# Latents kept in SBUF, and each head pair's keys, queries and values made one pair ahead

## The edit

The first stage now makes only the latents (kept in SBUF for all tokens), the rotary part of the keys, and keys, queries and values of the first pair (values of the first two pairs). The query weights are laid out as 128 columns a head: 64 of the content part, 32 of the rotary part, and the same 32 swapped; on the way out of PSUM one VectorE multiply with a table (ones, cos, cos, -sin, sin) gives 128 rows, and the keys carry the rotary part in both groups of 32 rows, so the score matmul sums them over 128 rows. The keys, queries and values of pair p+1 are made during the attention of pair p ("sides": 24 a pair, 40 where values are due, 216 in all), in PSUM banks 6 and 7, and VectorE takes them out. There is one set of accumulators; VectorE copies it to SBUF, and GpSimd multiplies by the reciprocal. The value matmuls run three units behind the scores and not two, with six probability buffers and not four. The feed-forward weights are loaded during the last pair, and the first loads of the feed-forward stage are issued during its chunks 1 and 2.

```diff
-def a1_order(NC):
+def first_order(NC):
     order = [("T", 0, t) for t in range(4)]
     for c in range(NC):
-        order += [("LAT", c, i) for i in range(4)]
-        order += [("KR", c, 0)]
-        order += [("K", c, i) for i in range(8)]
-        order += [("V", c, i) for i in range(8)]
-        order += [("Q", c, i) for i in range(8)]
-        if c + 1 < NC:
-            order += [("T", c + 1, t) for t in range(4)]
-        order += [("QR", c, i) for i in range(8)]
+        turn = [[("T", c + 1, t)] if c + 1 < NC else [] for t in range(4)]
+        order += [("LAT", c, i) for i in range(4)] + [("KR", c, 0)] + turn[0] + turn[1]
+        order += [("K", c, 0)] + turn[2] + [("Q", c, 0)] + turn[3] + [("Q", c, 1), ("V", c, 0), ("V", c, 1)]
     return order
+def pair_sides(NC, p):
+    if p + 1 >= NP:
+        return {}
+    todo = []
+    for c in range(NC):
+        todo += [("K", c, 0), ("Q", c, 0), ("Q", c, 1)]
+        if p % 2:
+            todo += [("V", c, 0), ("V", c, 1)]
+    spots = [(c, 3) for c in range(NC)] * 2
+    more = [(c, u) for c in range(1, NC) for u in range(6, 4 * c + 4, 2)]
+    n = len(todo) - len(spots)
+    spots += [more[(2 * i + 1) * len(more) // (2 * n)] for i in range(n)]
+    sides = {}
+    for spot, unit in zip(sorted(spots), todo):
+        sides.setdefault(spot, []).append(unit)
+    return sides
...
-    kD = dscr("kD", [NP, 128, S])
-    qD = dscr("qD", [NP, 128, S])
-    qrD = dscr("qrD", [4, 128, S])
-    krD = dscr("krD", [32, S])
-    vD = dscr("vD", [NP, 128, nt * 192])
...
+                for dst in (KB[0][0][96:128, cs], KB[0][1][64:96, cs], KB[0][1][96:128, cs]):
+                    e.dma_start(out=dst, in_=KB[0][0][64:96, cs]).then_inc(sem["kr_cp0"], 16)
+            for h in range(2):
+                for r in (64, 96):
+                    e.dma_start(out=KB[1][h][r:r + 32, 0:S], in_=KB[0][0][64:96, 0:S]).then_inc(sem["kr_cp1"], 16)
...
+            for n in range(NPC):
+                p, c = divmod(n, NC)
+                e.wait_ge(sem["atn_sb"], 2 * (n + 1))
+                e.dma_start(out=aD[p, :, c * 512:c * 512 + 512], in_=atn[n % 2][:]
+                            ).then_inc(sem["atn_st%d" % (n % 2)], 16)
+                if p == NP - 1 and 1 <= c <= 2:
+                    if c == 1:
+                        e.wait_ge(sem["pv_ps"], GP * (NP - 1))
+                    for b in range(2):
+                        e.wait_ge(sem["atn_st%d" % b], 16 * len(range(b, n, 2)))
+                    ffn_loads(0, c - 1, aD, xv)
+            e.wait_ge(sem["pv_ps"], G)
+            for b in range(2):
+                e.wait_ge(sem["atn_st%d" % b], 16 * len(range(b, NPC, 2)))
             ffn_moves(0, aD, xv, x2v)
...
+            def keys(b, p, c):
+                for k in range(2):
+                    ins = e.matmul(bank(b), W["wuk"][:, k * 1024 + p * 128:k * 1024 + p * 128 + 128],
+                                   ckv[:, k * S + c * 512:k * S + c * 512 + 512], start=(k == 0), stop=(k == 1))
+                return ins
+            def queries(b, hd, c):
+                for k in range(2):
+                    ins = e.matmul(bank(b), W["wuq"][:, k * 2048 + hd * 128:k * 2048 + hd * 128 + 128],
+                                   cq[:, k * S + c * 512:k * S + c * 512 + 512], start=(k == 0), stop=(k == 1))
+                return ins
+            def vals(b, q, c, hf):
+                for t in range(2):
+                    for k in range(2):
+                        o = k * S + (c * 4 + hf * 2 + t) * 128
+                        ins = e.matmul(bank(b, t * 256, t * 256 + 256), ckv[:, o:o + 128],
+                                       W["wuv"][:, k * 1024 + q * 256:k * 1024 + q * 256 + 256],
+                                       start=(t == 0 and k == 0), stop=(t == 1 and k == 1))
+                return ins
...
                 take(b)
-            e.wait_ge(sem["kr_ld"], 64)
-            for g in range(G + 2):
+            side = 0
+            for g in range(G + LAG):
                 if g < G:
                     p, c, u, nk = A2U[g]
                     s = p % 2
                     if u == 0 and p == 0:
-                        e.wait_ge(sem["first_ld%d" % c], 7 * 16)
-                    elif u == 0 and c == 0:
-                        e.wait_ge(sem["pair_ld%d" % s], 7 * 16 * ((p + 1) // 2))
+                        e.wait_ge(sem["k0_sb"], c + 1)
+                        e.wait_ge(sem["q0_sb"], 2 * (c + 1))
+                        e.wait_ge(sem["kr_cp0"], 48 * NC)
+                    elif u == 0:
+                        e.wait_ge(sem["k_sb"], (p - 1) * NC + c + 1)
+                        e.wait_ge(sem["q_sb"], 2 * ((p - 1) * NC + c + 1))
+                        if p == 1 and c == 0:
+                            e.wait_ge(sem["kr_cp1"], 64)
                     if g >= 2:
                         e.wait_ge(sem["ex_sb"], g - 1)
                     o = max(0, u - 4 * c) * 128
@@ -609,18 +612,35 @@
                         ins = e.matmul(bank((g % 2) * 2 + h, o, 512), KB[s][h][:, u * 128:u * 128 + 128],
                                        QB[s][h][:, c * 512 + o:c * 512 + 512], start=True, stop=True)
                     ins.then_inc(sem["sc_ps"], 1)
-                if g >= 2:
-                    p, c, u, nk = A2U[g - 2]
-                    s = p % 2
+                    for kind, cc, i in SIDES[p].get((c, u), []):
+                        b = 6 + side % 2
+                        side += 1
+                        take(b)
+                        if kind == "K":
+                            keys(b, p + 1, cc).then_inc(sem["k_ps"], 1)
+                            drained[b] = ("k_sb", p * NC + cc + 1)
+                        elif kind == "Q":
+                            queries(b, 2 * (p + 1) + i, cc).then_inc(sem["q_ps"], 1)
+                            drained[b] = ("q_sb", 2 * (p * NC + cc) + i + 1)
+                        else:
+                            vals(b, (p + 1) // 2, cc, i).then_inc(sem["v_ps"], 1)
+                            drained[b] = ("v_sb", 2 * (p // 2 * NC + cc) + i + 1)
+                if g >= LAG:
+                    p, c, u, nk = A2U[g - LAG]
                     n = p * NC + c
-                    e.wait_ge(sem["pt_rdy"], g - 1)
-                    if u == 0 and n >= 2:
-                        e.wait_ge(sem["atn_sb"], 2 * (n - 1))
+                    e.wait_ge(sem["pt_rdy"], g - LAG + 1)
+                    if u == 0:
+                        if p < 2:
+                            e.wait_ge(sem["v0_sb"], 2 * (c + 1))
+                        else:
+                            e.wait_ge(sem["v_sb"], 2 * ((p // 2 - 1) * NC + c + 1))
+                        if n:
+                            e.wait_ge(sem["acc_sb"], n)
                     o = max(0, u - 4 * c) * 128
+                    vo = u * 384 + (p % 2) * 192
                     for h in range(2):
-                        ins = e.matmul(bank(4 + (n % 2) * 2 + h, o, 512),
-                                       VB[s][:, u * 192 + h * 64:u * 192 + h * 64 + 128],
-                                       pt[(g - 2) % 4][:, h * 512 + o:h * 512 + 512],
+                        ins = e.matmul(bank(4 + h, o, 512), VB[p // 2 % 2][:, vo + h * 64:vo + h * 64 + 128],
+                                       pt[(g - LAG) % 6][:, h * 512 + o:h * 512 + 512],
                                        start=(u == 0), stop=(u == nk - 1))
                     ins.then_inc(sem["pv_ps"], 1)
...
+            for g in range(G + LAG + 2):
                 if g < G:
                     p, c, u, nk = A2U[g]
                     o = max(0, u - 4 * c) * 128
                     e.wait_ge(sem["sc_ps"], g + 1)
-                    if g >= 4:
-                        e.wait_ge(sem["pv_ps"], g - 3)
-                    e.activation(out=pt[g % 4][:].rearrange("p (h j) -> p h j", h=2)[:, :, o:512],
+                    if g >= 6:
+                        e.wait_ge(sem["pv_ps"], g - 5)
+                    e.activation(out=pt[g % 6][:].rearrange("p (h j) -> p h j", h=2)[:, :, o:512],
                                  in_=psum[:, (g % 2) * 1024:(g % 2) * 1024 + 1024]
                                  .rearrange("p (h j) -> p h j", h=2)[:, :, o:512],
                                  func=AF.Exp, scale=SCL_MLA).then_inc(sem["ex_sb"], 1)
-                if g - 2 in ends:
-                    n = ends[g - 2]
-                    e.wait_ge(sem["pv_ps"], g - 1)
-                    if n >= 2:
-                        e.wait_ge(sem["atn_sb"], 2 * (n - 1))
-                    b0 = 4 + (n % 2) * 2
-                    e.activation(out=lnd[n % 2][0:64, :], in_=bank(b0, 0, 512, 64, 128), func=AF.Ln)
-                    e.activation(out=lnd[n % 2][64:128, :], in_=bank(b0 + 1, 0, 512, 0, 64),
+                if g - LAG - 1 in ENDS:
+                    n = ENDS[g - LAG - 1]
+                    e.wait_ge(sem["acc_sb"], n + 1)
+                    if n:
+                        e.wait_ge(sem["atn_sb"], 2 * n)
```

(145 more changed lines are left out.)

251 lines of the change are left out of this document (83 added, 168 removed).

## The computation

```python
def _L0_attn_a_ref(x, W_DQ, W_UQ, W_QR, W_DKV, W_UK, W_UV, W_KR, W_O):
    D_MODEL, N_HEADS = (1024, 16)          # D_H 64, D_HR 32, D_LATENT 256
    c_q = x @ W_DQ
    Qc = (c_q @ W_UQ).reshape(B, S, N_HEADS, D_H).transpose(0, 2, 1, 3)
    Qr = rope((c_q @ W_QR).reshape(B, S, N_HEADS, D_HR).transpose(0, 2, 1, 3))
    c_kv = x @ W_DKV
    Kc = (c_kv @ W_UK).reshape(B, S, N_HEADS, D_H).transpose(0, 2, 1, 3)
    Kr = rope((x @ W_KR)[:, None, :, :])   # one for all heads
    V = (c_kv @ W_UV).reshape(B, S, N_HEADS, D_H).transpose(0, 2, 1, 3)
    scores = jnp.einsum('bhqd,bhkd->bhqk', concat(Qc, Qr), concat(Kc, Kr))
    scores = jnp.where(causal, jnp.clip(scores, -80.0, 80.0), -jnp.inf)
    weights = jax.nn.softmax(scores / jnp.sqrt(jnp.float32(d_qk)), axis=-1)
    return jnp.einsum('bhqk,bhkd->bhqd', weights, V) @ W_O
```

## The kernel as it stood

| what | us |
|---|---|
| median of 3 runs | 3347.42 (3346.31 to 3349.7) |
| profiled execution, its own time | 3347.77 |
| its span, slowest core | 3346.2 (cores 3325.8 to 3346.2) |
| TensorE busy | 2912.6 (87%) |
| ScalarE busy | 2086.1 (62%) |
| VectorE busy | 1615.7 (48%) |
| GpSimd busy | 612.0 (18%) |
| read from and written to HBM | 162.46 MB, 84.15 MB |

### Profiler output for the unedited kernel

How to read it: one execution, slowest core, us unless ns; L and a number is a source line. 1 busy time by engine, 2 the same in 40 slices (tenths; PEclk the granted TensorE clock), 3 DMA queues, 4 the chain that set the end, 5 groups by cost and what they waited for, 6 DMA issues and landing times.

```text
span 3346.2 us, 52016 instructions; the slowest of 8 cores (3325.8 to 3346.2 us)
## 1 busy us (share of the span) xinstructions
PE 2912.6 (87%) x14624; PEld 1184.8 (35%) x14624; DVE 1615.7 (48%) x3504; ACT 2086.1 (62%) x2708; POOL 612.0 (18%) x937
## 2 busy tenths in 40 slices
PE   5697888888888888888699996899999999689999
PEld 2243222222222222222244443334444443234444
DVE  3363444444444444444344453366666665335443
ACT  2365889888889898889345544245555554334455
POOL 3241000000000000000122222023333222344441
PEclk9898999898989898999799998899999998599999
DMA  9987120202020202000333323011111101213231
GB/s 180 234 276 183 44 57 7 57 7 59 6 59 6 59 6 59 6 9 6 113 73 114 120 82 117 26 39 33 36 37 31 37 19 39 85 39 114 88 114 76
DMA packets 136606, 230.31 MB, mean 69 GB/s; under 512 B 44112, under 2 KB 101456, under 8 KB 133072
## 3 DMA queue, kind: packets, MB, share of 16 engines
q1 hardware_dynamic: 130576, 207.19, 19.9%
q0 software_dynamic: 5760, 19.79, 3.4%
HBM read 162.46 MB, written 84.15 MB: 74 GB/s over the span
## 4 chain that ended last, share of the span: by engine, by line
PE 58%; ACT 22%; DVE 8%; issue 7%; DMA 2%; SPq 2%; POOL 1%; ACTq 0%; DVEq 0%; POOLq 0%
ACT pt L890 18%; PE psum L643 7%; PE psum L676 7%; PE psum L666 7%; PE psum L621 5%; PE psum L609 4%; PE psum L743 3%; PE psum L724 3%; PE psum L808 3%; PE psum L733 2%; PE psum L769 2%; PE psum L765 2%; PE psum L655 2%; PE psum L787 2%; PE psum L791 2%
## 5 line engine op out<-in xcount | busy, mean ns | idle before, releaser
L890 ACT ACTIVATE pt<-psum 128x1024 bf16<-128x1024 f32 (+3 forms) x1152 | 1040.0, 952 | 179.2 <-PE psum L609 173.3
L609 PE MATMUL psum<-QB,KB 96*128 96x512 bf16 (+3 forms) x2304 | 688.6, 381 | 146.4 <-ACT pt L890 126.6
L621 PE MATMUL psum<-pt,VB 128*128 128x512 bf16 (+3 forms) x2304 | 687.4, 381 | 72.1 <-DVE pt L1079 37.6
L1072 DVE TENSOR_SCALAR pt<-pt 128x1024 bf16<-128x1024 bf16 x896 | 377.8, 427 | 527.5 <-ACT pt L890 525.8
L930 ACT ACTIVATE hid<-psum,b_s 128x512 bf16<-128x512 f32 x512 | 350.6, 690 | 341.3 <-PE psum L666 332.2
L1253 POOL TENSOR_TENSOR ve<-mv,cst_s 128x1 f32<-128x1 f32 x128 | 57.1, 446 | 2044.2 <-DVE mv L1010 2044.2
L1182 DVE TENSOR_REDUCE mx<-psum 128x1 f32<-128x384 f32 (+2 forms) x512 | 255.0, 539 | 232.0 <-PE psum L769 213.1
L609 PEld LDWEIGHTS psum<-QB,KB 96*128 96x128 bf16 x2304 | 191.5, 101 | 486.1 <-issue 428.8
L621 PEld LDWEIGHTS psum<-pt,VB 128*128 128x128 bf16 x2304 | 179.2, 100 | 479.4 <-issue 438.5
L992 ACT ACTIVATE pc<-psum 128x1024 bf16<-128x1024 f32 (+2 forms) x192 | 190.5, 992 | 200.3 <-PE psum L791 200.3
L666 PE MATMUL psum<-pl,W_v 128*128 128x512 bf16 x1024 | 304.2, 379 | 2.2 <-DVE pl L1126 2.2
(11 more groups left out here) (115 smaller groups left out, 3416.3 us busy)
## 6 DMA issues: line engine op xcount, KB each, us to landing
xa<-x SPq DMA_DIRECT2D x32, 512.0 KB, 8.3
att<-aD SPq DMA_DIRECT2D x16, 1024.0 KB, 6.0
xr<-x SPq DMA_DIRECT2D x32, 512.0 KB, 6.9
x2D<-xr SPq DMA_DIRECT2D x32, 512.0 KB, 2.8
xc<-x2D SPq DMA_DIRECT2D x32, 512.0 KB, 4.0
xr<-x2D SPq DMA_DIRECT2D x32, 512.0 KB, 6.9
out<-xr SPq DMA_DIRECT2D x32, 512.0 KB, 2.7
vD<-vst SPq DMA_DIRECT2D x32, 384.0 KB, 6.1
```

What stands on the lines that cost most here:

```text
L609: ins = e.matmul(bank((g % 2) * 2 + h, o, 512), KB[s][h][:, u * 128:u * 128 + 128], QB[s][h][:, c * 512 + o:c * 512 + 512], start=True, st ...
L621: ins = e.matmul(bank(4 + (n % 2) * 2 + h, o, 512), VB[s][:, u * 192 + h * 64:u * 192 + h * 64 + 128], pt[(g - 2) % 4][:, h * 512 + o:h * ...
L890: e.activation(out=pt[g % 4][:].rearrange("p (h j) -> p h j", h=2)[:, :, o:512], in_=psum[:, (g % 2) * 1024:(g % 2) * 1024 + 1024] .rearra ...
L1072: e.tensor_scalar(out=pg, in0=pg, scalar1=P_HI, scalar2=P_LO, op0=ALU.min, op1=ALU.max).then_inc(sem["pt_rdy"], 1)
```

## Forecast, written ahead of the run

TensorE was taken to bound the first stage's chunks, ScalarE the attention stage. 3347 - 112 (first stage) - 80 (attention) - 12 (early loads) is 3143; a little back for colliding sides gives 3150 us, range 3080 to 3250.

## Timing with the edit

Change in run time: -5.1%.

The kernel after takes 3177.64 us (median of 4 runs, 3176.37 to 3178.22), the kernel before on the same chip 3347.18 us (3346.31 to 3349.7). The ratio is 0.9492, 95% interval 0.9475 to 0.9508: 5.1% faster. The prediction was 3150 us, range 3080 to 3250. All times here leave out executions in which one die ran some per cent longer at a lower granted clock; that leaves one run of the kernel with the values back at two behind, and two each of those with 40 sides and with earlier loads.

A forecast was written before the change was run, and what follows sets the result against it.

The forecast's parts named there:

- colliding side work: Attention stage: sides mostly fit in engine slack; a little given back for those that collide, raising the sum 3143 to 3150 us.
- Half of the idle time: Attention stage: ScalarE idles 166 us on late scores; running three units behind removes half of that, 80 us.
- The first stage: Before attention: less matmul work, no stores or 17.86 us load wait; attention starts at about 190, not 302: 112 us off.
- The fill: Start of the first stage: about 60 us, a little longer than before because ScalarE waits for two big memsets.
- The chunk: First stage, bounded by TensorE: 82 matmuls at 0.19 us, some 15.5 us a chunk against 25.6; eight end near 185.
- The end of attention: Way into the feed-forward stage: early loads take about 12 of the 13.79 us wait.
- The rest: Everything outside the first stage, attention and the wait before feed-forward: 1713 us, unchanged.
- The rival: Both stages: unhidden sides add 281 us, first stage gains only 60: about 3556 us; chance of slower 0.06.

## Review

### Why the prediction was right, and where its terms were off

The prediction (3150 us, range 3080 to 3250) took 112 us off the first stage, 80 off attention and 12 off the way into the feed-forward stage, and gave 7 back for colliding side work. Measured: 3177.64 us, 84.6, 78.4 and 11.9 us off, and 5.3 us more in all that follows.

**The main cause.** The gain of 169.7 us in span is the first stage, 84.6 us, and the attention stage, 78.4 us. The first stage owes its part to the work and the traffic that no longer stand ahead of attention (below); no run separates these. The attention stage owes its part to the value matmuls running three units behind the scores: that alone in the kernel before shortened the stage by 90.3 us, and taking it out of the kernel after lengthened it by 85.5 us. The prediction named this mechanism, and the runs show it: the waits of value matmuls for a clip fell from 66.8 to 3.2 us. It put all of ScalarE's idle time down to them, though, and with these waits gone ScalarE still stood idle for 93.8 us ahead of its exps; what those come from is open.

The size came out by luck. "Half of the idle time", 80 us, less 7 for colliding sides, was a guess at a sum of three: the distance gave 90.3 us, the copied-out accumulators, which the forecast did not count, gave 17.0, and the sides cost 0.17 us each, 29.6 us for the 176 that one run left out and some 37 for all 216, not 7. By the medians of the eight cores that is 93 + 16 - 37 = 72 us, against 74 measured.

**The first stage: the mechanism right, the size off.** The failed step is "eight chunks of 15.5 us after a fill of about 60 us, attention starts at about 190": it started at 217.6, and that is nearly the whole miss of the total. The fill was 9.4 us longer, the eight chunks 20 us, a wait of 4.2 us was not counted, and the forecast had added 6 us to its own sum:
- The fill. The first latent projection began at 69.4 us. Foreseen was that ScalarE waits for the memsets of the value buffers, but not that VectorE's normalisation stands still under them, 21.00 us and not 0.81, so that TensorE stands idle for 22.63 us ahead of the fourth tile and not for 2.44 as ahead of the third. With the memsets moved to the front, attention began 20.6 us sooner and the kernel took 3157.24 us.
- The chunk. Chunks followed 18.7 us apart, because the load queue, in order, issued the next input tiles behind the copies of the rotary key rows, and VectorE waited 41.0 us in all for input. The prediction compared the engines' work and did not ask when a load is issued. With the loads issued ahead of the copies the chunk took 14.53 us and the kernel 3149.5 us: the estimate of 15.5 us, from 0.19 us a matmul, was close to that. Its count was not: a chunk has 86 matmuls and not 82, with 54 projections, of which 8 are half as wide.
- A wait of 4.16 us for the last copies of key rows, ahead of the first score, was not counted either.

What remains of the stage's gain is work that is gone from before attention: 104 projections a chunk became 54, 8 of them half as wide, the stores and the 17.9 us wait for reloading went, and HBM traffic fell from 162.46 MB read and 84.15 MB written to 126.02 and 50.33 MB. How the gain splits between matmuls and traffic was not measured.

**The end of attention.** Loads issued during the last pair take the wait from 13.8 to 1.9 us, as forecast (12). No run isolates it, but the kernels without the early loads still wait 14.60 us (values three behind) and 18.89 us (accumulators copied out).

**The rest.** Forecast as unchanged, it is 5.3 us longer on the slowest core (core 3 before, core 2 after), but that lies within the differences between cores: over the eight it took 1707.8 to 1715.7 us before and 1710.0 to 1718.1 after, 0.9 us more by the medians.

**The rival** (sides not hidden, 1.3 us each, 3556 us) fell: leaving out 176 of the sides made the stage 29.6 us shorter, 0.17 us each. Its other half, a first stage held by its loads to 60 us of gain, came nearer: late loads cost 27.8 us, and 84.6 us of gain were left.

**The clock.** The prediction left it out. It rose from 0.93 to 1.00 in the attention stage, but with the values put back to two behind it was 0.98 in a stage of 1324.5 us, and with the values three behind in the kernel before 0.95 in one of 1227.1 us. So the higher clock is not the main thing that shortened the stage. In the kernel with 40 sides it was 1.00 over 800 us without any, so the sides are not what raised it. What did is open, and so is how much of the 90.3 and the 17.0 us it gave.

### What to carry to other kernels

Where an in-order queue feeds the engine that sets the pace, look at what stands ahead of the instruction that feeds it, and let the consumer of a longer chain run one more unit behind: that was worth more here than all side work cost. When work moves out of a stage, redo its limits: ask when each load is issued and behind what, and what a one-time fill on GpSimd holds up, not only how busy the engines will be. Undo the parts one at a time: 93 + 16 - 37 us looked like one effect of 74.

### What the hardware showed beyond that

A GpSimd memset held a VectorE `tensor_scalar` from fp32 in SBUF for its whole length (21.00 us against 0.81). The Trainium skill, "SBUF — State Buffer", section "Who interferes with whom", says that GpSimd and VectorE share one pair of SBUF ports, that a `tensor_scalar` in a two-port mode takes it, and that whoever comes first has it for the whole instruction; by that the normalisation, issued during the first memset, would wait for that one, 10.3 us. The trace agrees that it blocks fully, but it was held through both memsets, which ran back to back (43.39 to 64.00 us); here the measurement decides.

The same in small: with GpSimd idle (before, and with the values three behind) no clip on 128 x 1024 took more than 429 ns. In the kernels in which GpSimd multiplies beside it the median is still 427 ns, but single clips take up to 1492 ns, and the mean is 478 to 497 ns, 42 to 60 us of VectorE time over 896 clips. In the kernel after GpSimd ran two multiplies of 1.34 us from 1204.44 us on; the clip begun at 1205.25 took 820 ns and was done when the second was under way, and the next, begun during the second, took 1321 ns. Here each clip was held by one multiply only.

TensorE's clock fell after a pause of 1.83 us. Timeline of the kernel before with the values three behind, at a chunk end:
```profile
1101.48 0.59 PE L609 MATMUL psum<-QB,KB 96*128 96x512 bf16 x2 [1.83 <-ACT pt L890]
1101.91 0.99 PE L621 MATMUL psum<-pt,VB 128*128 128x512 bf16 x2
...
1102.69 1.06 PE L609 MATMUL psum<-QB,KB 96*128 96x512 bf16 x2
...
1105.76 0.60 PE L609 MATMUL psum<-QB,KB 96*128 96x512 bf16 x2
```
The first two score matmuls behind the pause still take 0.59 us at 2.4 GHz (granted clock 1.00); the next pairs take 1.06 us at 1.2 GHz (granted clock 0.50 from 1102.69 to 1104.70 us), until a pair is back at 0.60 us (1.00 from 1105.70 us). Two exps behind them (begun at 1103.91 and 1105.61) waited 0.65 and 0.68 us for their scores, so this chunk end cost more than the pause itself.
